# Turning round the products that scatter messages to their nodes: 32-wide one-hots stationary in four column tiles

### Which function is being tuned?

```python
h = x
for _ in range(2):                       # passes 0 and 1
    edge_input = concatenate([h[ei], h[ej], edge_attr], axis=-1)
    m_ij = relu(edge_input @ We1 + be1) @ We2 + be2
    h = h + segment_sum(m_ij, ej, num_segments=N)
x = layernorm(x + h + bias)
# pass 2, with loops of weight 1 added and norm = dinv[src] * ew * dinv[dst]
out = segment_sum((x @ weight.T)[src] * norm[:, None], dst, num_segments=n)
x = layernorm(x + relu(out + bias) + x)
```

### Which lines change?

The scatter is turned round. Each chunk's one-hot of its own destinations, now 128x32, is stationary and the chunk's 128 message columns (130 in pass 0, where a column of ones and one of weights are appended) stream. Chunk c writes PSUM partitions 32(c mod 4) to 32(c mod 4)+31, so four chunks fill one 128-row block, and eight fill two. ScalarE copies the two blocks to `kept` in SBUF, and two products with the 128x64 placement one-hots `spot` (two more in pass 0 for the counts) accumulate the 128x64 window, which VectorE adds as before. The merge of a group is placed in TensorE's program one step later; in pass 2 it stands ahead of the next P item's products, and the copy stands at the P item in ScalarE's program. The eight bf16 products of pass 0 and the splitting of the weights go.

```diff
+LANES = 32
+QUAD = P // LANES
+MW = P + 2
...
-        msg = [sb(f"msg{s}", [P, CH, P]) for s in range(2)]
-        hot = [sb(f"hot{s}", [P, CH, 2, W]) for s in range(2)]
-        tally = [sb(f"tally{s}", [P, CH, 4], bf16) for s in range(2)]
+        msg = [sb(f"msg{s}", [P, CH, MW]) for s in range(2)]
+        hot = sb("hot", [P, 4 * CH * LANES])
+        spot = [sb(f"spot{s}", [P, 2, W]) for s in range(2)]
+        kept = sb("kept", [P, 2, MW])
...
+        def ps_lane(s, c, width):
+            q, h = c % QUAD, c // QUAD
+            return ps[q * LANES:(q + 1) * LANES, 4 + s, h * width:(h + 1) * width]
+
+        def ps_lanes(s, width):
+            return ps[:, 4 + s, 0:2 * width].rearrange("p (h f) -> p h f", h=2)
+
         def ps_agg(s):
-            return ps[:, 4 + s, 0:W]
+            return ps[:, 4 + s, 2 * MW:2 * MW + W]
 
         def ps_cw(s):
-            return ps[0:4, 4 + s, W:2 * W]
+            return ps[0:2, 4 + s, 2 * MW + W:2 * MW + 2 * W]
 
...
-            def tally_products(s):
+            def lane_sums(s, j, rows_of_chunk, width, c0, c1):
+                for c in range(c0, c1):
+                    last = nc.tensor.matmul(ps_lane(s, c, width), lane_hot[s][j][:, c, :], rows_of_chunk[:, c, :],
+                                            start=True, stop=True)
+                return last
+
+            def merge_lanes(s, width):
+                for h in range(2):
+                    last = nc.tensor.matmul(ps_agg(s), kept[:, h, 0:P], spot[s][:, h, :], start=(h == 0), stop=(h == 1))
+                if width > P:
+                    for h in range(2):
+                        last = nc.tensor.matmul(ps_cw(s), kept[:, h, P:width], spot[s][:, h, :],
+                                                start=(h == 0), stop=(h == 1))
+                return last
+
...
                     def sums(g, s):
                         n = nth(p, g)
                         if again(p, g):
+                            pe.wait_ge(lanes_kept, n - 1)
                             pe.wait_ge(agg_added, n - 1)
                         if p == 0:
                             pe.wait_ge(hotw_made, g + 1)
-                            tally_products(s)
                         else:
                             pe.wait_ge(hot_made, n + 1)
                         pe.wait_ge(relu_done, 2 * n + 1)
-                        sum_products(p, s, 0, HALF)
+                        lane_sums(s, 0, msg[s][:, :, 0:width], width, 0, HALF)
                         pe.wait_ge(relu_done, 2 * n + 2)
-                        sum_products(p, s, HALF, CH).then_inc(scat_mm, 1)
+                        lane_sums(s, 0, msg[s][:, :, 0:width], width, HALF, CH).then_inc(scat_mm, 1)
+
+                    def merge(g, s):
+                        n = nth(p, g)
+                        pe.wait_ge(lanes_kept, n + 1)
+                        pe.wait_ge(spot_made, n + 1)
+                        merge_lanes(s, width).then_inc(agg_mm, 1)
 
...
+                        if type(g) is not int or g > 0:
+                            merge(g - 1, 1 - s)
                         if q is None:
                             keep_clock()
                         sums(g, s)
...
                         pe.wait_ge(photw_made, m + 1)
+                        if not (type(m) is int and m < 2):
+                            pe.wait_ge(plane_kept, m - 1)
                         if added is not None:
                             pe.wait_ge(sums_added, added)
-                        scatter_products(2, slot).then_inc(pscat_mm, 1)
+                        lane_sums(slot, 1, gat[slot], P, 0, CH).then_inc(pscat_mm, 1)
+
+                    def merge3(m, slot):
+                        pe.wait_ge(plane_kept, m + 1)
+                        pe.wait_ge(pspot_made, m + 1)
+                        merge_lanes(slot, P).then_inc(pmerge_mm, 1)
 
                     def step3(i, at, g, n):
                         r = TURN[:at].count(TURN[at])
                         start = type(i) is int
                         if TURN[at] == "P":
 
+                            if not (start and r == 0):
+                                merge3(n - 1, (r + 1) % 2)
                             scatter3(n, r % 2, i, at, None if start and r < 2 else adds(i, at))
...
+                        def keep_lanes(g, s):
+                            n = nth(p, g)
+                            act.wait_ge(scat_mm, n + 1)
+                            if p > 0 or type(g) is not int or g > 0:
+                                act.wait_ge(agg_mm, n)
+                            nc.scalar.copy(kept[:, :, 0:width], ps_lanes(s, width)).then_inc(lanes_kept, 1)
+
                         def relu(g, s, k, j, q):
+                            if type(g) is not int or g > 0:
+                                keep_lanes(g - 1, 1 - s)
                             if type(g) is not int or g < NG - 1:
                                 one_hots(g + 1, 1 - s, k + s)
...
+                def keep_lanes3(m, slot):
+                    act.wait_ge(pscat_mm, m + 1)
+                    if not (type(m) is int and m == 0):
+                        act.wait_ge(pmerge_mm, m)
+                    nc.scalar.copy(kept[:, :, 0:P], ps_lanes(slot, P)).then_inc(plane_kept, 1)
...
                     if TURN[at] == "P":
+                        keep_lanes3(n, r % 2)
                         return
...
-            def one_hot(s, ids, window):
-                return V.tensor_tensor(hot[s][:, :, 0, :], window[:, :].unsqueeze(1).to_broadcast([P, CH, W]),
-                                       ids.unsqueeze(2).to_broadcast([P, CH, W]), ALU.is_equal)
-
-            def tally_up(s, g):
-                V.tensor_copy(tally[s][:, :, 1:4].rearrange("p c w -> p w c"), wp[:, :, bass.ds(g * CH, CH)])
-                return V.tensor_copy(hot_bf(s), hot[s][:, :, 0, :])
-
-            def weigh(s, g):
-                return V.tensor_tensor(hot[s][:, :, 1, :], hot[s][:, :, 0, :],
+            def lane_one_hot(s, g):
+                return V.tensor_tensor(lane_hot[s][0], iota_row[:, 0:LANES].unsqueeze(1).to_broadcast([P, CH, LANES]),
+                                       crel[:, bass.ds(g * CH, CH)].unsqueeze(2).to_broadcast([P, CH, LANES]),
+                                       ALU.is_equal)
+
+            def lane_weigh(s, g):
+                return V.tensor_tensor(lane_hot[s][1], lane_hot[s][0],
+                                       ws[:, bass.ds(g * CH, CH)].unsqueeze(2).to_broadcast([P, CH, LANES]), ALU.mult)
+
+            def place_lanes(s, g):
+                for h in range(2):
+                    last = V.tensor_scalar(spot[s][:, h, :], iota_row[:, :],
+                                           spot_col[:, bass.ds(g, 1), h], None, ALU.is_equal)
+                return last
+
+            def weight_column(s, g):
+                return V.tensor_copy(msg[s][:, :, P + 1:MW], ws[:, bass.ds(g * CH, CH)].unsqueeze(2))
+
...
+            def spot_columns():
...
+                V.tensor_tensor(picked.rearrange("r (g c) -> r g c", c=QUAD), cbase.rearrange("r (g c) -> r g c", c=QUAD),
+                                mine_quad[:, :].unsqueeze(1).to_broadcast([P, 2 * NG, QUAD]), ALU.mult
+                                ).then_inc(spot_ready, 1)
+                dve.wait_ge(spot_ready, 6)
+                V.tensor_reduce(spot_col[:, :, :].rearrange("r g h -> r (g h)"),
+                                picked.rearrange("r (g c) -> r g c", c=QUAD), AX.X, ALU.add).then_inc(spot_ready, 1)
+                dve.wait_ge(spot_ready, 7)
+                V.scalar_tensor_tensor(spot_col[:, :, :], spot_col[:, :, :], quad_lof[:, 0:1],
+                                       base_bc[:, :].unsqueeze(2).to_broadcast([P, NG, 2]), ALU.add, ALU.subtract
+                                       ).then_inc(spot_ready, 1)
+                dve.wait_ge(spot_ready, 8)
...
-                        dve.wait_ge(scat_mm, n + 1)
+                        dve.wait_ge(agg_mm, n + 1)
                         if p == 0:
-                            c = cw[0:4, bass.ds(b, W)]
+                            c = cw[0:2, bass.ds(b, W)]
                             V.tensor_tensor(c, c, ps_cw(s), ALU.add)
                         a = aggT[:, bass.ds(b, W)]
                         V.tensor_tensor(a, a, ps_agg(s), ALU.add).then_inc(agg_added, 1)
...
                         n = nth(p, g)
                         if again(p, g):
                             dve.wait_ge(scat_mm, n - 1)
-                        one_hot(s, drel[:, bass.ds(g * CH, CH)], iota_row).then_inc(hot_made, 1)
+                        lane_one_hot(s, g).then_inc(hot_made, 1)
                         if p == 0:
-                            dve.wait_ge(hot_made, n + 1)
-                            tally_up(s, g).then_inc(hotw_made, 1)
+                            weight_column(s, g).then_inc(hotw_made, 1)
+
+                    def placement(g, s):
+                        n = nth(p, g)
```

(86 more changed lines are left out.)

75 lines of the change are left out of this document (35 added, 40 removed).

### What does the profiler show before the change?

How to read it: one execution, slowest core, us unless ns; L and a number is a source line. 1 busy time by engine, 2 the same in 40 slices (tenths; PEclk the granted TensorE clock), 3 DMA queues, 4 the chain that set the end, 5 groups by cost and what they waited for, 6 DMA issues and landing times.

```text
span 2415.2 us, 50508 instructions
## 1 busy us (share of the span) xinstructions
PE 2206.5 (91%) x15282; PEld 1709.7 (71%) x15282; DVE 1396.0 (58%) x3830; ACT 895.9 (37%) x1461; POOL 1702.9 (71%) x1772
## 2 busy tenths in 40 slices
PE   2899999999999999899999999999999779999996
PEld 2677666667767666666666666666666579999995
DVE  2765565655555552655555555555453467777875
ACT  2443434444333442334444334444343332322322
POOL 3677777777777776377777777777777377767763
PEclk8999999999999999899999999999999889999998
DMA  5333333333333333333333333333333212112111
GB/s 143 90 104 101 102 102 102 103 99 101 102 100 102 103 101 94 111 93 102 100 100 101 100 102 102 102 99 99 100 102 101 66 47 52 50 49 51 48 47 49
DMA packets 156160, 218.70 MB, mean 91 GB/s; under 512 B 73955, under 2 KB 107609, under 8 KB 155950
## 3 DMA queue, kind: packets, MB, share of 16 engines
q0 software_dynamic: 56272, 115.27, 18.7%
q1 hardware_dynamic: 92638, 98.41, 14.5%
q10 hardware_dynamic: 7168, 4.09, 0.7%
HBM read 207.48 MB, written 10.12 MB: 90 GB/s over the span
## 4 chain that ended last, share of the span: by engine, by line
POOL 45%; issue 30%; PE 17%; DMA 3%; DVE 3%; ACT 1%; POOLq 1%; SPq 0%; DVEq 0%; ACTq 0%
POOL gat L524 45%; PE ps L728 6%; PE ps L719 6%; PE ps L595 3%; DMA gat<-dst_row 1%; DMA gat<-p_dram,idx 1%; DMA gat<-z_dram,idx 1%; DMA cbase_dram<-cint 0%; PE ps L634 0%; PE ps L658 0%; PE ps L584 0%; PE ps L618 0%; PE ps L802 0%; DVE node_a L1216 0%; DVE msg L1235 0%
## 5 line engine op out<-in xcount | busy, mean ns | idle before, releaser
L524 POOL DMA_INDIRECT gat<-p_dram,idx x1422 | 1366.6, 961 | 470.4 <-issue 430.8
L658 PE MATMUL ps<-node_a,x 128*128 128x512 bf16 x2400 | 727.8, 385 | 0.0
L1235 DVE TENSOR_TENSOR msg<-ps,gat 128x512 f32<-128x512 f32 (+1 forms) x404 | 252.8, 627 | 683.9 <-DMA gat<-p_dram,idx 592.3
L1216 DVE TENSOR_SCALAR node_a<-ps,row_id 128x512 bf16<-128x512 f16 x1200 | 486.6, 474 | 45.1 <-PE ps L641 36.0
L595 PE MATMUL ps<-hot,msg 128*128 128x64 f32 x3232 | 425.4, 278 | 81.8 <-ACT msg L920 78.2
L595 PEld LDWEIGHTS ps<-hot,msg 128*128 128x128 f32 x3232 | 389.3, 192 | 108.3 <-ACT msg L920 96.8
L658 PE MATMUL ps<-node_a,adj 128*128 128x512 bf16 x1200 | 461.1, 384 | 0.0
L584 PEld LDWEIGHTS ps<-rhs,lhs 96*128 96x128 f32 x3232 | 397.6, 194 | 52.8 <-ACT lhs L901 23.1
L524 POOL DMA_INDIRECT gat<-z_dram,idx x328 | 322.2, 982 | 155.6 <-issue 99.4
L584 PE MATMUL ps<-rhs,lhs 96*128 96x128 f32 x3232 | 400.8, 278 | 24.1 <-ACT lhs L901 16.6
L658 PEld LDWEIGHTS ps<-node_a,x 128*128 128x128 bf16 x2400 | 238.1, 103 | 247.0 <-issue 15.4
(11 more groups left out here) (158 smaller groups left out, 1859.1 us busy)
## 6 DMA issues: line engine op xcount, KB each, us to landing
dbc<-dst_row SPq DMA_DIRECT2D x202, 256.0 KB
lhs<-eaT SPq DMA_DIRECT2D x202, 128.0 KB
gat<-p_dram,idx POOLq DMA_INDIRECT x1422
rhs<-q_dram SPq DMA_DIRECT2D x202, 32.0 KB
gat<-z_dram,idx POOLq DMA_INDIRECT x328
idx<-src_g SPq DMA_DIRECT2D x243, 4.0 KB
p_dram<-node_a ACTq DMA_DIRECT2D x12, 256.0 KB
q_dram<-node_b SPq DMA_DIRECT2D x12, 256.0 KB, 3.6
```

Source lines behind the costliest of these rows:

```text
L524: return pool.indirect_dma_start(out=out_, out_offset=None, in_=table, in_offset=bass.IndirectOffsetOnAxis(ap=index, axis=0))
L658: mm = nc.tensor.matmul(ps_own, p_part[k][:, t, :], shot[j % 2][:, t - t0, :, :].rearrange("p j e -> p (j e)"), start=(t == 0 and k == 0), ...
L1216: last = V.tensor_scalar(shot[j % 2][:, t - t0, :, :].rearrange("p j e -> p (j e)"), ps_ids, row_id[:, t:t + 1], None, ALU.is_equal)
L1235: V.tensor_tensor(msg[s][:, c0:c1, :], ps_pre(s, h)[:, 0:(c1 - c0) * P].rearrange("p (c f) -> p c f", f=P), gat[s][:, c0:c1, :], ALU.add). ...
```

### What were the times without the change?

| | |
|---|---|
| time, median of 3 | 2410.26 us |
| the profiled execution's own time | 2415.21 us |
| its span | 2415.2 us |
| TensorE matmul busy | 2206.5 us (91%) |
| GpSimd busy | 1702.9 us (71%) |
| VectorE busy | 1396.0 us (58%) |
| ScalarE busy | 895.9 us (37%) |
| chain that ended last | POOL 45%, issue 30%, PE 17%, DMA 3%, DVE 3% |

### Faster or slower?

About level: a run takes 0.44% more time than it did.

The turned-round kernel takes 2423.94 us (median of 13 runs, 2420.01 to 2434.57), the kernel before on the same chip 2415.22 us (13 runs, 2410.15 to 2420.43). The ratio, of the means of the runs, is 1.0044, 95% interval 1.0028 to 1.0059: slower by 9 to 11 us. The profiled execution took 2420.01 us itself, with a span of 2418.2 us, 3 us above the span of before.

A forecast was written before the change was run, and what follows sets the result against it. The prediction took GpSimd's gathers to bound passes 0 and 1 and TensorE pass 2. Waits of 39 + 6 less 23 us saved gave +22; 5 absorbed and 1 for pass ends gave +18: 2428 us, range 2400 to 2462.

The forecast's parts named there:

- The direction: Whole kernel: slower by over 0.2%, given a chance of 0.68; faster by over 0.2% was given 0.20.
- Passes 0 and 1 are set by the gathers: Passes 0 and 1: 7 gathers take a group's 8.8 us; cheaper TensorE products change nothing while it stays below that.
- Both passes keep their time within 3 us: Passes 0 and 1 with their ends: time expected to stay the same within 3 us.
- 1 us in the sum for the pass ends: Ends of the passes: 1 us added to the predicted sum.
- saves about 0.55 us of TensorE, 23 us in all: Pass 2, P items: cheaper scatter less two placement products (0.45 us) saves about 0.55 us each, 23 us over 41 items.
- The eight scatter products were priced at 0.5 to 1.0 us: Pass 2 scatter: 0.5 to 1.0 us if four column tiles overlap, against 1.8 to 1.9 us before.
- TensorE waits 1.3 us for ScalarE at each of the 30 items: Pass 2, E items: next adjacency waits for lane copy, sums copy and first block copy, 1.3 us with hand-overs; 39 us.
- 0.65 us for the merge of ten P items: Pass 2: ten P items that follow a P wait some 0.65 us each for their merge, 6 us.
- Idle time of TensorE absorbs 5 us of this: Pass 2: the 2.7 us per turn in which TensorE already idles may absorb 5 us of the added time.

### Why was the prediction right, and where it was not?

The forecast was 2428 us, slower, within 2400 to 2462; the time is 2423.94 us, beside 2415.22 us of the kernel before. The direction and the main cause were right. That the sum came so near is in part luck: several of its terms were well off, and the errors cancelled.

The main cause of the outcome is the order of ScalarE's program: the new copy of the scatter's result from PSUM to SBUF (the lane copy), which waits for the scatter, was put ahead of copies and one-hots that were ready and that TensorE needs next. With the order mended in both places the same products take 2382.58 us, 0.9813 (0.9787 to 0.9839) of the kernel before on the same chip, and the span falls from 2418.2 to 2378.8 us. The change without this order is a gain; the place of the copy took more than all of it.

- **Passes 0 and 1 are set by the gathers, so cheaper products give nothing.** Right. TensorE is busy 158 us less over the kernel, most of it in these passes, and the gathers still come at 1.25 us each without a wait.
- **Both passes keep their time within 3 us, their ends included; 1 us in the sum for the pass ends.** Wrong twice. The ends, from the last gather of a pass to the first of the next, grew by 6.4 and 6.8 us: in the last six groups the scatter, the lane copy, the one-hots of the edges and the edge products follow each other with nothing to cover ScalarE's part (a step of 10.0 us, where the kernel before took 8.2 us and the gathers need 8.8 us). With the one-hots moved ahead of the lane copy the ends were 32.6 and 32.3 us again, and the kernel 10.1 us shorter in span. And the gathers themselves grew shorter by 7.8 and 10.1 us, for which the prediction had no term. In the trace of before 44 gathers of pass 0 and 22 of pass 1 take over 0.98 us instead of 0.94 us, and lose 8.1 and 9.8 us; after, 6 and 10 do, and lose 0.9 and 1.2 us. All but three of the 66 start while VectorE makes its 128x512 comparison or, in pass 0, casts the result to bf16, and end when that is done; the change halved the one and took out the other. Together it is -5 us in the profiled pair, by two errors of some 15 us.
- **An item of pass 2 that gathers and scatters one group (a P item) saves about 0.55 us of TensorE, 23 us in all.** Right: TensorE is busy 24.2 us less in 420 us of pass 2. The eight scatter products were priced at 0.5 to 1.0 us and took 0.65 us. Eight products of 128 columns in a row would take 1.84 us at 0.23 us each, and 0.36 us for one of 200 columns (8 in 2.87 us) says that this time goes with the columns streamed; so the eight, which stream 128 columns too, do overlap. The Trainium skill says so of tiles ("TensorEngine Tiling (Array Packing)", Key Properties: "Different tiles can execute LdWeights and Matmul in parallel"); by that rule, the trace agrees.
- **TensorE waits 1.3 us for ScalarE at each of the 30 items of dense products (E items), and 0.65 us for the merge of ten P items, 45 us.** Right in kind, too high in size. TensorE's waits at the start of E items come to 36.0 us, of which ScalarE's copies ended 25.4 us and VectorE's one-hots 10.6 us; those for the merge come to 4.9 us. With the copies moved ahead of the lane copy the waits for ScalarE there were gone, 14.7 us for VectorE were left, and pass 2 fell from 449.5 to 427.5 us. So the order cost some 22 us, not 39. The kernel before had none of VectorE's waits; whether they come from the placement one-hots that VectorE now makes too, or from a TensorE that arrives earlier, was not taken apart.
- **Idle time of TensorE absorbs 5 us of this.** This term was too small. By the trace the sum is 41 us of waits less 24 us of work, +17 us, and the gathers of pass 2 took 3.0 us more: some 14 us were absorbed. The kernel before idled 16.2 us from 1950 to 2370 us, 10.2 us of it waiting for gathered rows; after, no such wait is left, as a TensorE that comes later finds the rows there.
- **The end of the kernel** had no term of its own beside that 1 us: from the last gather to the end it is 41.1 us instead of 36.0 us. With the copies moved it was 39.5 us, so 1.6 us of the 5.1 are the order's too; the rest, scatter, copy and merge of the last group in a row, was not taken apart.

Put together from the trace: -8 -10 us for the gathers, +13 us at the two pass ends, +3 us in pass 2, +5 us at the end of the kernel, and the start nearly even. That is the 3.0 us by which the spans of the profiled pair differ; the medians differ by 8.7 us.

The sign of the result does not hold everywhere. Both kernels were timed side by side three times: twice the ratio was 1.0044, and once, on a chip of its own, 0.9944 (0.9923 to 0.9966). The turned-round kernel took 2420 to 2427 us in all three, the kernel before 2415, 2419 and 2436 us. With half-width comparisons in passes 0 and 1 the kernel before took 24 us less than its 2436 us there. That points to gathers held up by VectorE, but no trace of the kernel before at 2436 us exists, so it is argued and not shown.

### What carries over to other kernels?

When a change adds an instruction that waits, look at what stands behind it in the same engine's program and was ready earlier. An engine at 40% busy can set the time through its order alone: here moving ScalarE's work in two places, with none saved, took 39 us off the span, over four times the loss that was measured. And a chain that is covered in the steady part of a loop must be counted again for its last steps, where the work that covered it is missing.

### What did the runs show of the hardware that was not expected?

A gather of GpSimd is held up by VectorE only when it starts while a certain operation runs, and then until that operation is done. In pass 1 of the kernel before:

```profile
1432.08 0.69 DVE L1082 TENSOR_TENSOR hot<-iota_row,drel 128x512 f32<-128x512 f32 x1
1432.15 1.44 POOL L524 DMA_INDIRECT gat<-p_dram,idx  x1 [0.30 <-issue]
1432.69 2.44 DVE L1216 TENSOR_SCALAR node_a<-ps,row_id 128x512 bf16<-128x512 f16 x6
1433.89 0.94 POOL L524 DMA_INDIRECT gat<-p_dram,idx  x1 [0.30 <-issue]
```

The gather that starts 0.07 us after the comparison takes 1.44 us and ends 0.82 us after the comparison does; the next one, which lies wholly beside the `TENSOR_SCALAR` run, takes 0.94 us. Of the gathers of pass 1 that start 0.12 to 0.37 us after the comparison's start all 7 are slow, with a mean of 1.27 us; of those that start within 0.12 us of it 15 of 87 take over 0.98 us, all of them behind its start; of the 73 that start about 1.25 us after it none. All 22 slow ones end 0.81 to 0.83 us after the comparison. Both engines run at the same 8.8 us a group, VectorE's step is released by landed gathers, and so the same gather can meet the same operation for many groups. After the change VectorE's one-hot comes at another moment, mostly 0.25 us after a gather's start and not before it (70 gathers, none slow):

```profile
1436.10 0.94 POOL L542 DMA_INDIRECT gat<-p_dram,idx  x1 [0.30 <-issue]
1436.21 0.22 DVE L1265 TENSOR_TENSOR aggT<-aggT,ps 128x64 f32 x1 [0.35 <-issue]
1436.38 0.43 DVE L1139 TENSOR_TENSOR hot<-iota_row,crel 128x256 f32<-128x256 f32 x1
```

The mean gather of pass 1 falls from 959 to 949 ns (from 1030 to 1880 us). The two runs on the cost of width agree. With the comparison of the kernel before at half its width, the slow gathers of pass 1 took 1.16 us in the mean instead of 1.39 us, and again ended 0.81 to 0.83 us after it; but more gathers started just behind it, 53 were slow instead of 22, and the mean of all stayed at 960 ns. One wide comparison more in the kernel after held up 32 gathers and cost 2 to 3 us a pass. That the moment decides whether a gather is held up was read from the traces; no run moved it alone.

The Trainium skill describes the port pair that VectorE and GpSimd share as a lock, for a VectorE operation with two inputs in SBUF against a GpSimd operation that reads SBUF: whichever "starts first gets the pair for the whole instruction; the other fully blocks" ("SBUF — State Buffer", SBUF: two separate sides). The trace agrees: the comparison has two inputs in SBUF and the gather reads its indices there, a gather that starts behind it waits until it ends, 1.44 us instead of 0.94 us, and gathers beside the `TENSOR_SCALAR` run, which reads `ps` in PSUM, keep their 0.94 us.
